# Token maximum of the logits over the slot tiles: three elementwise maxima in place of one strided reduction

### Which function is being tuned?

```python
def _L0_ffn_ref(x, phi, ln_g, ln_b, w1, b1, w2, b2):
    ...
    logits = jnp.einsum('bmd,npd->bmnp', x, phi_n)
    D = jax.nn.softmax(logits, axis=1)
    C = jax.nn.softmax(logits.reshape(bsz, m, n * p), axis=-1)
    Xs = jnp.einsum('bmd,bmnp->bnpd', x, D)
    hdn = _layernorm(Xs, ln_g[:, None, :], ln_b[:, None, :])
    ...
    Y = jnp.einsum('bsd,bms->bmd', Ys, C)
    return Y
```

### What was edited?

The one reduction over a strided view of `LT` becomes three elementwise maxima of contiguous halves: tiles 0 to 3 with 4 to 7 (792 columns) into a new tile `tok_four`, then its tiles 0 and 1 with 2 and 3 (396 columns, in place), then tile 0 with tile 1 (198 columns) into `tok_part`. Each waits for the one before by a semaphore.

```diff
+        tok_four = sb("tok_four", [128, SJ // 2, TOK])
...
+        tfour_ready = sem("tfour_ready")
+        ttwo_ready = sem("ttwo_ready")
...
                 wait_past(dve, tpartT_ready, i)
-                dve.tensor_reduce(tok_part[:, :], LT(i)[:, :, :].rearrange("p j t -> p t j"), AX.X,
-                                  ALU.max).then_inc(tpart_ready, 1)
+                dve.tensor_tensor(tok_four[:, :, :], LT(i)[:, 0:SJ // 2, :], LT(i)[:, SJ // 2:SJ, :], ALU.max
+                                  ).then_inc(tfour_ready, 1)
+                dve.wait_ge(tfour_ready, i + 1)
+                dve.tensor_tensor(tok_four[:, 0:2, :], tok_four[:, 0:2, :], tok_four[:, 2:4, :], ALU.max
+                                  ).then_inc(ttwo_ready, 1)
+                dve.wait_ge(ttwo_ready, i + 1)
+                dve.tensor_tensor(tok_part[:, :], tok_four[:, 0, :], tok_four[:, 1, :], ALU.max
+                                  ).then_inc(tpart_ready, 1)
```

### What did one profiled run look like?

One profiled execution on the slowest core, in us unless ns is written; L12 is line 12 of the kernel. 1 busy time (PEld: TensorE's weight loads), 2 busy tenths in 40 slices (PEclk: granted clock), 3 DMA queues, 4 the chain that ended last, 5 costly groups with the idle time before them and its releaser, 6 DMA issues.

```text
span 542.3 us, 9626 instructions; the slowest of 8 cores (536.1 to 542.3 us)
## 1 busy us (share of the span) xinstructions
PE 490.6 (90%) x3618; PEld 455.5 (84%) x3618; DVE 372.8 (69%) x857; ACT 248.6 (46%) x608; POOL 115.4 (21%) x110
## 2 busy tenths in 40 slices
PE   7959799999999999999979868999998989999997
PEld 6948688988879888888868867898988979999996
DVE  1586889979799798997986657856656577423121
ACT  0444385665965848648566342333232323333000
POOL 4240412315233143251231022211011011000000
PEclk9978899999999999999979997999999989898989
DMA  8410000211302314011142229999999999993011
GB/s 229 158 45 2 2 0 24 84 60 45 120 3 57 106 31 133 1 52 67 30 137 86 59 80 332 285 288 263 272 272 273 273 297 280 299 253 100 4 54 34
DMA packets 33862, 70.38 MB, mean 130 GB/s; under 512 B 3928, under 2 KB 22472, under 8 KB 33720
## 3 DMA queue, kind: packets, MB, share of 16 engines
q1 hardware_dynamic: 32856, 68.54, 44.1%
q10 hardware_dynamic: 960, 1.22, 0.9%
HBM read 51.08 MB, written 6.08 MB: 105 GB/s over the span
## 4 chain that ended last, share of the span: by engine, by line
PE 40%; DVE 25%; DMA 16%; ACT 12%; issue 5%; POOL 1%; SPq 1%; DVEq 0%; ACTq 0%; POOLq 0%
DMA ein<-ys 11%; PE ps L1354 9%; ACT S L547 6%; DVE den L659 5%; PE ps L1267 5%; PE ps L392 5%; DVE tok_part L891 4%; PE ps L794 3%; DMA cys<-ys 3%; PE ps L1242 3%; ACT PT L556 3%; PE ps L453 2%; PE ps L1248 2%; PE ps L432 2%; PE ps L376 2%
## 5 line engine op out<-in xcount | busy, mean ns | idle before, releaser
L1279 ACT ACTIVATE hid<-ps,b1T 128x128 f32<-128x128 f32 x192 | 53.1, 375 | 109.7 <-PE ps L1248 109.7
L547 ACT ACTIVATE S<-S,mn 99x99 f32<-99x99 f32 x192 | 61.9, 407 | 23.6 <-DVE mn L646 23.6
L736 PE MATMUL ps<-xn2T,phiT 96*128 96x198 f32 x256 | 48.8, 339 | 0.6 <-ACT xn2T L511 0.6
L1322 DVE COPY ys<-ps 128x384 f32<-128x384 f32 x32 | 17.8, 557 | 45.2 <-DMA ein<-ys 35.0
L794 PE MATMUL ps<-xn,E 99*128 99x193 f32 x256 | 46.8, 330 | 1.9 <-ACT E L828 1.2
L736 PEld LDWEIGHTS ps<-xn2T,phiT 96*128 96x128 f32 x256 | 44.0, 194 | 1.0 <-ACT xn2T L511 0.8
L794 PEld LDWEIGHTS ps<-xn,E 99*128 99x128 f32 x256 | 41.8, 189 | 3.2 <-ACT E L828 1.4
L698 POOL TENSOR_TENSOR k_rest<-qk_twice,k_high 32x594 fp32r<-32x594 f32 x22 | 29.4, 1338 | 70.5 <-ACT k_high L526 69.4
L1313 DVE TENSOR_SCALAR ehT<-ps,gT,bT 128x128 f32<-128x128 f32 x96 | 33.2, 401 | 13.4 <-PE ps L1226 13.3
L1242 PE MATMUL ps<-ehT,ew 128*128 128x128 f32 x312 | 40.5, 280 | 0.0
L1242 PEld LDWEIGHTS ps<-ehT,ew 128*128 128x128 f32 x312 | 39.5, 197 | 0.3 <-issue 0.3
(11 more groups left out here) (129 smaller groups left out, 964.4 us busy)
## 6 DMA issues: line engine op xcount, KB each, us to landing
ew<-in_w SPq DMA_DIRECT2D x44, 576.0 KB, 10.4
early<-in_w SPq DMA_DIRECT2D x20, 576.0 KB, 11.0
ein<-xs SPq DMA_DIRECT2D x64, 96.0 KB, 2.1
ein<-ys SPq DMA_DIRECT2D x56, 96.0 KB, 7.0
early<-in_xT SPq DMA_DIRECT2D x8, 594.0 KB, 5.2
combine_scratch<-Td SPq DMA_DIRECT2D x6, 792.0 KB, 4.7
CT_all<-combine_scratch SPq DMA_DIRECT2D x6, 792.0 KB, 10.5
out<-h_all SPq DMA_DIRECT2D x8, 148.5 KB
```

The lines of the kernel that those rows point to most:

```text
L547: p = act.activation(s, s, ACT.Exp, bias=mn[:, t, n:n + 1], scale=-1.0)
L736: mm = pe.matmul(ps[:, logits_bank(i, k), (j % 2) * TOK:(j % 2 + 1) * TOK], phiT[:, c, j, :], xn2T[:, c, :], start=(c == 0), stop=(c == 1))
L1279: g = act.activation(hid[p % 2][:, u, m, :], ps[:, hidden_bank(p, u), m * 128:(m + 1) * 128], ACT.Gelu, bias=b1T[:, m, 2 * p + u:2 * p + u ...
```

### How long did it take before?

| | |
|---|---|
| time before, median of 3 runs | 543.65 us (541.79 to 545.31) |
| the profiled execution | 544.13 us, span of its slowest core (core 7) 542.3 us |
| spans of the 8 cores | 536.1 to 542.3 us, granted clock 0.946 to 0.961 |
| busy share of the span | PE 90%, DVE 69%, ACT 46%, POOL 21% |
| share of the chain that ended last | PE 40%, DVE 25%, DMA 16%, ACT 12% |
| line 891 (`tok_part`) | 8 times, 2984 ns each, 4% of that chain |

### What happened to the run time?

Run time went up by 4.1%.

The changed kernel took 573.69 us (median of 5 runs, 564.79 to 583.25), the kernel before 543.65 us. In three of the five runs one die ran at a lower clock than the other; without them the ratio to the kernel before is 1.0414, 95% interval 1.0346 to 1.0481, that is about 566 us. Slower was forecast, but 553 us with a range up to 557.

A forecast was written before the change was run, and what follows sets the result against it. The prediction took VectorE's strided maximum, with TensorE waiting on it, to lie on the path. 6 x 1.9 = +11.4 us, -1.1 for the last turn and -0.5 for the expert stage gave +9.8, 553.4 us; range 540 to 557 us.

The forecast's parts named there:

- The strided maximum lies on the path in all seven turns: VectorE's reduction in the turns: reached without idle time, 2.91 us of the chain, its result taken by TensorE 0.04 us later.
- By itself the tree takes 1.9 us: The three elementwise maxima on VectorE, undisturbed: 0.98 + 0.57 + 0.36 = 1.9 us in place of 2.98, 1.1 us less.
- VectorE, with two operands in SBUF, stands still until GpSimd's instruction is done, and the reduction does not: VectorE beside GpSimd: a 396-column subtraction takes 0.96 us in place of 0.57; the one-operand reduction keeps its 2.98 us.
- Alternating, the tree ends 4.8 us after its start, 1.9 us later than the reduction: Six turns with three GpSimd key splits: maxima begin at 228.96, end at 233.8; tok_part some 1.9 us later than 231.94.
- TensorE and the next scores come as much later as tok_part: Behind the maximum in six turns: TensorE and the next scores are delayed with tok_part, some 1.9 us.
- In the sixth turn +1.9: One of the six turns with key splits, each charged 1.9 us for the later tok_part.
- In the last turn -1.1: The last turn, without key splits: the three maxima save 1.1 us against the reduction.
- the -0.5 us forecast for the expert stage: The eighth strided maximum, in the expert stage: a gain of 0.5 us at most.
- +11.4: Six turns with key splits beside the maximum, 1.9 us later each: 6 x 1.9 = +11.4 us.

### Why the prediction had the direction right and the size wrong

The main cause of the slowdown is that the token maximum comes 1.5 us later in six of the turns, because its three elementwise maxima alternate with GpSimd's key splits, and that TensorE's longer idle before it lets the granted clock fall. The turns (from the first maximum to the seventh) grew from 214.8 to 233.1 us. With filler matmuls that keep TensorE busy in the wait they took 222.4 us: 7.6 us of the 18.3 remain as lateness, 10.7 us were the clock.

- The strided maximum lies on the path in all seven turns: right in the first six, wrong in the last. With the reduction left as it was and only made 1.4 us late in six turns, the kernel took 562.8 us, 1.036 of the kernel before; with the tree at its undisturbed speed each of the first five turns shrank by 1.0 us. In the last turn TensorE takes the result only behind 16 matmuls of the logits that start before it is ready.
- By itself the tree takes 1.9 us: right. It measured 1.97 us where GpSimd's splits were cut to 8 columns (536.4 us, 0.986 of the kernel before), against 2.98 for the reduction.
- VectorE, with two operands in SBUF, stands still until GpSimd's instruction is done, and the reduction does not: right. The maximum of 198 columns takes 0.37 us alone and 1.35 us beside a split; the reduction took 2.98 us with full splits and with small ones, and the kernel before with small splits took 545.4 us, within the uncertainty of the kernel before. The Trainium skill says it on its page "SBUF — State Buffer", section "Who interferes with whom": "A DVE instruction with two SBUF inputs contends with a GpSimd instruction that reads SBUF", and on trn2 a tensor_reduce never does. The traces agree with both, with the numbers just given.
- Alternating, the tree ends 4.8 us after its start, 1.9 us later than the reduction: right in kind, too large by 0.3 us. It ended after 4.50 us, 1.5 us later. Most of the difference is in GpSimd's part: the second and third split ran 1.23 and 1.16 us on from the end of the maximum that held each of them, where the forecast charged nearly the whole split, 1.3 to 1.4 us.
- TensorE and the next scores come as much later as tok_part: this step failed. Three of the first five turns grew by 3.2 us, one by 4.8, and only one by the 1.5 us of the tree. TensorE had waited 0.95 us for the maximum and kept a granted clock of 1.00 (2.4 GHz). Waiting 2.46 us, it came back to a clock that fell to 0.50 (1.2 GHz); in a typical turn the matmuls of v and of the dispatch, which follow, took 4.3 us in place of 2.6. The sum took every following row at its duration at full clock, and nothing in it asked what a longer idle does to the clock, though the kernel before runs at 0.50 for 6 us of its sixth turn, behind a wait of 2.93 us.
- In the sixth turn +1.9: wrong. With fillers the stretch from the sixth maximum to the seventh took 40.62 us, 40.54 before. The delay was made up later in the turn, where the kernel before loses the clock already: before, TensorE waited 2.93 us for another input and ran at 0.50 for 6 us behind it; with fillers it waited 2.66 us there and ran at 0.50 for some 3.4 us only. In the changed kernel, without fillers, the turn took 42.99 us.
- In the last turn -1.1: wrong. The tree was 1.1 us shorter in the last turn, but TensorE does not wait for it there; in the run with small splits, where the clock held, this turn took 35.4 us against 35.5 before. In the changed kernel its clock fell, the 16 matmuls of the logits took 4.57 us in place of 2.96, and the turn took 37.1 us. What came of the -0.5 us forecast for the expert stage cannot be told: the rest of the span scatters by more than 5 us between cores.

With the measured pieces the forecast becomes 5 x 1.5 = 7.5 us for the lateness and 10.7 us for the clock, +18.2 us; the turns grew by 18.3. The 10.7 us are the difference between the run with fillers and the changed kernel, not a price worked out beforehand. The forecast had +11.4 - 1.1 - 0.5 = +9.8 us and no term for the clock.

### What carries over to other kernels?

Before a reduction is replaced by elementwise operations, look at what GpSimd runs beside it: an operation with two operands in SBUF takes turns with GpSimd's, so three short ones can each wait for one long one, and the count of operations matters more than the count of columns. When a wait of TensorE grows, price the matmuls behind it at both levels of the clock and look in the trace before for waits that it did not survive (here one of 2.93 us). A wait of 2.46 us cost the clock in five of six turns, one of 0.95 us in none; this is what these turns did and no limit to count on, as in the last turn the clock fell behind waits of 0.73 and 0.65 us. Fillers in the wait tell the clock's part from the delay's part in one run.

### What did the runs show of the hardware that was not expected?

- The same idle of TensorE, about 2.46 us, ends in different ways: in turn 1 the clock held (36.35 us), in turns 2 and 6 it stood at 0.50 for 6 us or more (39.6 us for turn 2), in turns 3 to 5 it fell for part of the next stage (38.0 us each). On all eight cores the changed kernel shows this same sequence. With the reduction made late, the long fall came in turn 2 on three cores and in turn 3 on five. What decides it was not tried.
- In the last turn TensorE has two short waits, 0.73 and 0.65 us with 0.55 us of matmuls between them, in all kernels. The clock held behind them on all eight cores in the kernel before and with small splits, fell on one core with the reduction made late, on six with the tree and fillers, and on all eight with the tree alone. Why is open.
- The waiting is mutual: beside the tree a GpSimd key split that takes 1.30 us took up to 2.00 us, and its wait ended with VectorE's instruction, not in proportion to it.
